# Two attention passes taken by halves of their keys, and the second pass's first rows copied within SBUF

**Profiler page.** How to read it: one execution, slowest core, us unless ns; L and a number is a source line. 1 busy time by engine, 2 the same in 40 slices (tenths; PEclk the granted TensorE clock), 3 DMA queues, 4 the chain that set the end, 5 groups by cost and what they waited for, 6 DMA issues and landing times.

```text
span 848.2 us, 16513 instructions
## 1 busy us (share of the span) xinstructions
PE 821.8 (97%) x6261; PEld 301.9 (36%) x6263; DVE 539.8 (64%) x1426; ACT 773.4 (91%) x869; POOL 169.5 (20%) x370
## 2 busy tenths in 40 slices
PE   8999999999999999999999999999999999999996
PEld 3222323333323433343333433343333343343444
DVE  5265666768857787876663577665654267686656
ACT  5899999999999999999999999999999998899871
POOL 3110000100001601033000511023200254263220
PEclk9899999999999999999999999999999999999998
DMA  6755414142602631262140421321231231062000
GB/s 190 244 171 186 175 39 155 70 138 77 236 26 85 227 137 38 94 229 76 45 143 26 132 94 38 137 88 38 76 124 51 76 113 50 26 199 89 14 14 14
DMA packets 48306, 88.57 MB, mean 104 GB/s; under 512 B 5088, under 2 KB 14432, under 8 KB 48224
## 3 DMA queue, kind: packets, MB, share of 16 engines
q1 hardware_dynamic: 47456, 85.95, 29.8%
q0 software_dynamic: 288, 1.05, 0.4%
q10 hardware_dynamic: 480, 0.48, 0.2%
HBM read 51.03 MB, written 35.65 MB: 102 GB/s over the span
## 4 chain that ended last, share of the span: by engine, by line
PE 78%; ACT 12%; DVE 6%; issue 3%; DMA 0%; ACTq 0%; DVEq 0%
PE ps L998 37%; PE ps L976 22%; ACT probs L820 12%; PE ps L946 6%; PE ps L862 3%; PE ps L953 3%; PE ps L871 3%; PE ps L931 2%; PE ps L1029 1%; DVE th L1406 1%; DVE hT L1407 1%; PE ps L867 1%; PE ps L1037 0%; DVE sums_t L1235 0%; DVE mid_part L1396 0%
## 5 line engine op out<-in xcount | busy, mean ns | idle before, releaser
L820 ACT ACTIVATE probs<-ps 128x1024 f32<-128x1024 f32 x800 | 750.5, 1057 | 47.8 <-PE ps L976 44.8
L998 PE MATMUL ps<-probs,v_st 128*32 128x512 f32 (+3 forms) x3584 | 428.0, 560 | 3.1 <-issue 2.4
L976 PE MATMUL ps<-q_st,k_st 32*128 32x512 f32 (+3 forms) x1792 | 265.9, 460 | 7.1 <-ACT probs L820 6.4
L976 PEld LDWEIGHTS ps<-q_st,k_st 32*128 32x128 f32 x1792 | 120.1, 182 | 280.4 <-ACT probs L820 194.6
L728 POOL TENSOR_SCALAR_AFFINE_SELECT probs<-probs 128x256 f32<-128x256 f32 x256 | 102.8, 424 | 150.7 <-ACT probs L820 148.8
L998 PEld LDWEIGHTS ps<-probs,v_st 128*32 128x32 f32 x3584 | 76.2, 108 | 114.3 <-issue 72.0
L696 POOL COPY v_st<-v_all 128x256 f32<-128x256 f32 (+1 forms) x65 | 29.6, 465 | 366.8 <-PE ps L998 359.6
L1235 DVE STREAM_TRANSPOSE sums_t<-ps 128x512 f32<-128x512 f32 x32 | 22.9, 716 | 46.5 <-PE ps L998 45.9
L1376 DVE COPY mid_qkv<-ps 128x384 f32<-128x384 f32 x32 | 17.9, 558 | 41.5 <-PE ps L946 40.3
L953 PE MATMUL ps<-yTp,w_hid 128*128 128x512 f32 x84 | 30.9, 449 | 3.6 <-DVE gate_sb L1401 2.5
L1376 DVE COPY prep_qkv<-ps 128x384 f32<-128x384 f32 x24 | 13.4, 558 | 28.8 <-PE ps L946 28.4
(11 more groups left out here) (190 smaller groups left out, 640.9 us busy)
## 6 DMA issues: line engine op xcount, KB each, us to landing
k_st<-parts_scratch SPq DMA_DIRECT2D x47, 512.0 KB, 3.5
parts_scratch<-mid_part SPq DMA_DIRECT2D x34, 512.0 KB, 4.4
q_st<-parts_scratch SPq DMA_DIRECT2D x63, 256.0 KB, 3.9
parts_scratch<-prep_part SPq DMA_DIRECT2D x28, 512.0 KB, 5.1
k_st<-parts_scratch SPq DMA_DIRECT2D x16, 256.0 KB, 2.8
xT<-in_xT SPq DMA_DIRECT2D x8, 256.0 KB, 4.4
x_all<-in_x SPq DMA_DIRECT2D x8, 256.0 KB, 5.3
out<-yo SPq DMA_DIRECT2D x7, 256.0 KB, 2.3
```

Source lines behind the costliest of these rows:

```text
L820: nc.scalar.activation(probs[:, k % PS, :, 0:w], slot(k)[:, :, 0:w], ACT.Exp).then_inc(probs_ready, 1)
L976: last_ = mm(slot(k)[:, e, at:at + n], k_st[row, p % KB, kt * P:(kt + 1) * P], q_st[row, p % KB, lo:HALF], start=True, stop=not shifted)
L998: last_ = mm(acc[HR * h:HR * (h + 1), lo:HALF], v_st[:, p % VB, kt, h, :], probs[:, (2 * s + h // 2) % PS, h % 2, at:at + n], start=FIRST[ ...
```

**Timings so far.**

| what | value |
|---|---|
| time, median of 3 runs | 855.15 us |
| the three runs | 855.15, 850.17, 855.26 us |
| span of the profiled execution (its own time is not listed apart) | 848.2 us |
| TensorE matmuls busy | 821.8 us, 97% |
| ScalarE busy | 773.4 us, 91% |
| VectorE busy | 539.8 us, 64% |
| granted TensorE clock, 16 to 20, 20 to 24, 24 to 28 us | 1.00, 0.65, 0.50 of full |
| granted TensorE clock, 28 to 100 us | 1.00 |
| rows of pass 0 from chunk 0's part: 64 KB each, issue to landing | 2.1 to 2.2 us |
| keys of pass 0 from chunk 1's part: 64 KB each, issue to landing | 4.9 us |
| stores of chunk 0's and later parts in the first 70 us: 512 KB each | 4.7 us |

**Reference program.**

```python
qkv = jnp.einsum('bnc,fc->bnf', x, qkv_w)
q, k, v = jnp.split(qkv, 3, axis=-1)
q = l2norm(q)
k = l2norm(k)
...                                  # split into heads
attn = jnp.einsum('bhnd,bhkd->bhnk', q * scale, k * scale)
attn = attn / temperature
attn = jax.nn.softmax(attn, axis=-1)
out = jnp.einsum('bhnk,bhkd->bhnd', attn, v)
```

**Change tried.** The first pair of passes goes through its sixteen steps in another order: pass 0's keys 0 to 511, pass 1's keys 0 to 511, pass 0's keys 512 to 1023, pass 1's keys 512 to 1023. Pass 1's queries and first 512 keys are copied to `q_st` and `k_st` from chunk 0's part within SBUF, by eight more transfers on SyncE's queue. Chunk 0's four stores to the scratch come behind the copies of chunk 1's keys, and pass 1's second 512 keys alone are read back from the scratch, with a semaphore of their own.

```diff
--- before.py
+++ after.py
@@ -65,6 +65,8 @@
     a, z = p, p + 1
     if not layer:
         kts = [[(x, kt)] for x in (a, z) for kt in range(KT)]
+        if not p:
+            kts = [[(x, kt)] for n in range(2) for x in (a, z) for kt in range(n * TC, (n + 1) * TC)]
     elif qh:
         one = lambda x: [[(x, 0)], [(x, 1)], [(x, 5), (x, 7)], [(x, 2)], [(x, 4)], [(x, 3)]]
         kts = one(a) + [[(a, 6), (z, 6)]] + one(z)
@@ -483,7 +485,7 @@
     x_first_in, x_rest_in, head_copied = sem("x_first_in"), sem("x_rest_in"), sem("head_copied")
     pool_consts, flags_made, late_consts = sem("pool_consts"), sem("flags_made"), sem("late_consts")
     rows_in = [sem(f"rows_in{n}") for n in range(KB)]
-    more_rows_in = sem("more_rows_in")
+    more_rows_in, second_rows_in = sem("more_rows_in"), sem("second_rows_in")
     v_in, more_v_in = sem("v_in"), sem("more_v_in")
     scores_ready = sem("scores_ready")
     probs_ready = sem("probs_ready")
@@ -533,10 +535,10 @@
 
         return b * NH2 + (NH2 if layer == 0 else qh + 1)
 
-    def first_rows(eng, u, dst, y):
-
-        part = job["prep"]["part"][0:P // PRODUCTS, u, y % PARTS if u else y // PARTS, :]
-        eng.dma_start(dst[y:P:PRODUCTS, 0, 0:HALF].bitcast(F32), part.bitcast(F32)).then_inc(rows_in[0], 16)
+    def first_rows(eng, p, u, dst, y):
+
+        part = job["prep"]["part"][p * HR:(p + 1) * HR, u, y % PARTS if u else y // PARTS, :]
+        eng.dma_start(dst[y:P:PRODUCTS, p, 0:HALF].bitcast(F32), part.bitcast(F32)).then_inc(rows_in[p], 16)
 
     def parts_sent(eng, name, u, n):
 
@@ -572,7 +574,7 @@
         def load_rows(p):
             layer, b, qh, g = PASSES[p]
             for u in range(2):
-                parts_sent(sp, layer_job[layer], u, 1 if p == 1 and u == 0 else chunks_needed(layer, b, qh))
+                parts_sent(sp, layer_job[layer], u, chunks_needed(layer, b, qh))
             if p >= KB:
 
                 sp.wait_ge(scores_ready, 2 * (LAST_STEP[p - KB] + 1))
@@ -609,16 +611,20 @@
         for u, dst in ((1, k_st), (0, q_st)):
             sp.wait_ge(parts_ready["prep"], 2 - u)
             for y in range(PRODUCTS // 2):
-                first_rows(sp, u, dst, y)
-        store_parts("prep", 0, 1)
-        store_parts("prep", 0, 0)
+                first_rows(sp, 0, u, dst, y)
+        for u, dst in ((1, k_st), (0, q_st)):
+            for y in range(PRODUCTS):
+                first_rows(sp, 1, u, dst, y)
         sp.wait_ge(flags_made, 1)
         far_scores = sp.value_load(far_any[0:1, 0:1], min_val=0, max_val=1)
         sp.wait_ge(parts_ready["prep"], 3)
         for y in range(PRODUCTS):
             sp.dma_start(k_st[y:P:PRODUCTS, 0, HALF:S].bitcast(F32),
                          job["mid"]["part"][0:P // PRODUCTS, 1, y % PARTS, :].bitcast(F32)).then_inc(more_rows_in, 16)
-        load_rows(1)
+        store_parts("prep", 0, 1)
+        store_parts("prep", 0, 0)
+        parts_sent(sp, "prep", 1, 2)
+        rows(1, 1, k_st[:, 1, HALF:S], slice(HALF, S), second_rows_in)
         store_parts("prep", 1, 0)
 
         def shift_rows(p):
@@ -806,7 +812,7 @@
             for u, dst in ((1, k_st), (0, q_st)):
                 act.wait_ge(parts_ready["prep"], 2 - u)
                 for y in range(PRODUCTS // 2, PRODUCTS):
-                    first_rows(act, u, dst, y)
+                    first_rows(act, 0, u, dst, y)
 
         head()
 
@@ -961,11 +967,13 @@
             s, tiles_ = k // 2, STEPS[k // 2][1]
             for p in dict.fromkeys(x[0] for x in tiles_):
                 if k % 2 == 0 and FIRST[p] == s:
-                    pe.wait_ge(rows_in[p % KB], 32 * (p // KB + 1) + (32 * PRODUCTS - 32 if p % KB == 0 else 0))
+                    pe.wait_ge(rows_in[p % KB], 32 * (p // KB + 1) + (32 * PRODUCTS - 32 if p % KB < 2 else 0))
                     if shifted:
                         shifts(p)
             if k % 2 == 0 and tiles_[0][0:2] == (0, TC):
                 pe.wait_ge(more_rows_in, 16 * PRODUCTS)
+            if k % 2 == 0 and tiles_[0][0:2] == (1, TC):
+                pe.wait_ge(second_rows_in, 16)
             if k >= SLOTS:
 
                 pe.wait_ge(probs_ready, k - SLOTS + 1)
@@ -1008,6 +1016,9 @@
                 pe.wait_ge(probs_ready, k)
             if p == 0:
                 pe.wait_ge(more_rows_in, 16 * PRODUCTS)
+            elif p == 1:
+                pe.wait_ge(second_rows_in, 16)
+            if p == 0:
                 pe.wait_ge(pool_consts, POOL_CONSTS + 1)
             for r in range(NR):
                 h, t = divmod(r, TC)
@@ -1388,6 +1399,7 @@
                     dve.wait_ge(more_rows_in, 16 * PRODUCTS)
                 if k == 1 and (name, c) == ("prep", 2):
                     dve.wait_ge(rows_in[0], 32 * PRODUCTS)
+                    dve.wait_ge(rows_in[1], 32 * PRODUCTS)
                 if name == "prep" and k == 0:
                     ch.link(ts(part[:, 0, 0, :], side, tcol, None, ALU.mult))
                     stt(out=part[:, 0, 1, :], in0=side, scalar=tcol, in1=part[:, 0, 0, :].bitcast(F32), op0=ALU.mult,
```

**Predicted.** The prediction took ScalarE's exponentials and the score matmuls feeding them as the bound. From 855.15 us it took 0.2 us for step 4's key wait and 2 us for slower executions: 853 us, range 848 to 857.

**After the run.** About level: a run takes 0.35% less time than it did.

| | before | changed |
|---|---|---|
| executions | 20 | 20 |
| median | 850.51 us | 848.85 us |
| lowest to highest | 849.17 to 855.26 us | 846.93 to 852.03 us |
| mean | 851.98 us | 849.00 us |
| executions at 854 us or more | 8 | 0 |

The ratio of the times is 0.9965, 95% interval [0.9952, 0.9977]: faster by 0.35%, about 3 us. The medians stand 1.66 us apart. The times of before fall into two groups, twelve executions from 849.2 to 851.0 us and eight from 854.3 to 855.3 us, and the upper group has gone. Of the three times that stood ahead of the prediction, two belonged to the upper group. The later batches of the kernel before show the same two groups, but with executions between them too: of 35, eleven took 854 us or more and ten took 851.3 to 853.5 us.

A forecast was written before the change was run, and what follows sets the result against it.

The forecast's parts named there:

- The price of the wait: Step 4's wait for chunk 1's keys: 0.8 us of weight-load idle, mostly behind the sum matmuls, so worth about 0.2 us.
- The start of the sum: Whole kernel before the change: 855.15 us, the time from which the predicted savings of 0.2 and 2 us were subtracted.
- In slower executions those keys may land later still: Chunk 1's keys at step 4: saving their later landing gains 2 us, about half the 5 us between repeats of before.
- The 2.66 us of ScalarE's idle time: ScalarE before 28.76 us: 2.66 us idle, owed to TensorE at half clock, whose work the change does not reduce.
- What is added has slack: SyncE's eight added issues, about 0.6 us each, land before 24 us; step 4 comes at about 29.7 us.
- The rival: Added transfers slow pass 0's last rows, or delayed stores hold back passes 2 and 3: ScalarE idles 4 us more, 859 us.

**Why the prediction was partly wrong.**

**The main cause of the measured outcome** is one wait, taken away by the order of the steps. A step makes the scores of 128 keys for one pass, and the first pass goes through them in order, so that in the kernel before its fifth step, step 4, is the first to read the keys of chunk 1 (keys 512 to 1023). The last of their four copies landed 10.3, 10.5 and 10.6 us after ScalarE's first exponential in three profiled executions with the transfers of the kernel before, while TensorE, at full clock, is ready for step 4 about 8 us after it. The new order puts pass 1's first four steps there, on keys of chunk 0. Two experiments show it from both sides. The kernel before with that wait alone taken away (four steps reading other keys) took 849.19 us, 0.9972 [0.9957, 0.9987] of before; the changed kernel with that wait alone put back took 851.00 us, 0.9993 [0.9975, 1.0011]. The whole change took 848.85 us, 0.9965 [0.9952, 0.9977].

Two terms of the prediction's sum, 855.15 - 0.2 - 2, failed: the price of this wait, and the time that the sum starts from.

**The price of the wait, 0.2 us.** The prediction said that the wait lies mostly behind the sum matmuls, so that it is worth about 0.2 us. That holds for the one execution that was read, and it was taken for every execution. There the clock was at half (1.2 of 2.4 GHz) from 21 to 28 us, TensorE was ready for step 4 only at 29.65 us, and the keys had landed at 29.5 us: two limits ended together. In another execution of the kernel before the clock was at half for some 3 us, and TensorE idled 0.84 us for the keys. At full clock it idled 1.82 us (the changed kernel with the wait put back) and 2.23 us (the changed kernel with the old order). So the term measured 0.8 us in one execution and about 2 us where the clock held, not 0.2 us. From the first exponential to step 4's it took 11.02 us in the profile that was read, 11.10, 10.50 and 11.20 us in the other three, and 8.62 us in the changed kernel. The 2.4 us between the profiles before and after are not this wait's price, as the clock differs too; the two experiments are what ties the gain to the wait.

The times bear this out. The execution that was read had a mean granted clock of 0.991. Seven listed executions of the kernel before with that mean clock took 850.2 to 850.8 us; six such executions of kernels without the wait (the changed kernel, the same with the stores ahead again, the kernel before with the wait taken away) took 850.3 to 850.6 us. A mean does not say where the clock fell, but it looks as if in executions like the one that was read the change gains next to nothing, as the prediction said; its gain lies in the others.

**The start of the sum, 855.15 us.** This was the median of three executions of which two lay in the upper group, the one at 854 us and more; over 20 executions the median was 850.51 us. The profile that was read spans 848.2 us, and the executions listed here took 2.0 to 2.4 us more than their spans, which makes it an execution of about 850.4 us by estimate, one of the lower group. The sum thus took its terms from one group and its start from the other. As a time, 853 us lies 0.3% above what the kernel before took as a rule, while the measured change was 0.35% the other way. As a difference, the forecast of 2.2 us compares with 1.7 us by medians and 3.0 us by means. The measured 848.85 us lies inside the range of 848 to 857 us, near its lower end.

**"In slower executions those keys may land later still: 2 us."** The mean over executions fell from 851.98 to 849.00 us, and the executions at 854 us and more went; they were absent without that wait and came back with it. That the size of 2 us fits is luck: it was half of the spread of three times, and its reason, later keys, was not seen. The landing varied by 0.3 us over the three executions; what varied was when TensorE was ready, 8 us after the first exponential at full clock and 10.4 us in the execution that was read. No execution of the upper group was profiled. What the profiles show is that an idle TensorE at this wait can be followed by a fall of the clock, with eight sum matmuls at 1.93 us in place of 1.06 us in a stretch that feeds ScalarE directly. That this second fall makes the upper group is argued from its mean clock of 0.990 in three kernels, and stays open, as some executions at 850.2 us had 0.991.

**"The 2.66 us of ScalarE's idle time belong to TensorE at half clock; the change takes no work from it."** True of the work, but not a floor under the gain, since the clock need not fall in an execution. With the keys' wait gone, half clock for about 3 us cost 0.9 us (9.54 us from the first exponential to step 4's, against 8.62 us where the clock held). While the wait stood, a fall of the clock was largely hidden behind it: 11.02 us with half clock for 7 us, 11.20 us with none ahead of the wait.

**"What is added has slack."** Right. The eight added copies landed 2.1 to 2.2 us after their issue, the read of pass 1's later keys was issued at 32.41 us (forecast: near 31 us), and up to 65 us TensorE waited for no rows but pass 0's first. The rival (the delayed stores hold back later passes, 859 us) did not come about in the change; but with the stores moved in the kernel before, and pass 1's rows still read from the scratch, TensorE idled 3.12 us for them and the kernel took 854.49 us. The copies within SBUF are what keeps this rival away. For a transfer issued by GpSimd, the Trainium skill's page "DMA: Bandwidth & Descriptors" (section "Anatomy of one DMA — SWDGE (gpsimd) path") gives a fixed part of about 2.0 us, with the time of the bytes on top. The copies here were issued by SyncE and ScalarE, and the traces come near that figure with 2.1 to 2.2 us in all for 64 KB with no large store beside them; they show medians of 3.8 to 5.0 us for the same 64 KB beside the 512 KB stores.

**The parts of the change** are the order of the steps, the copies within SBUF for pass 1, and the stores' place behind the key copies. The order carries the gain, by taking the wait away. The copies let pass 1 start at step 4; that the order without them would lose is argued from the trace of before, where pass 1's rows are issued at 29.25 us and step 4 begins at 29.65 us, and was not run. Copies and stores' place without the new order gave 850.91 us, 0.9983 [0.9965, 1.0002], and TensorE idled 2.23 us for the keys in the profiled execution. The stores' place is not needed, as far as the intervals can tell: with the stores ahead again the kernel took 849.35 us, 0.9971 [0.9954, 0.9989], since chunk 1's keys are wanted four steps later.

**What to carry to other kernels.**

When two limits end at nearly the same moment in a profile, the price of either is near nothing in that execution alone; in another execution of the same kernel one of them may end earlier, and the other then stands bare. So measure from a fixed event (here the first exponential) to the step in question in more than one execution. Here that interval stayed at 11.0 to 11.2 us while the clock did not, which pointed to the transfer, and taking the wait away confirmed it. And where the times of a kernel fall into groups, three executions don't give its baseline: take the groups' shares first, look to which group the profiled execution belongs, and give the forecast as a difference.

**What the hardware showed that was not expected.**

The granted clock's fall in the first 30 us differs between executions of the same instructions: half speed (1.2 of 2.4 GHz) from about 21 to 28 us in one execution of the kernel before, between 24 and 28 us in another. The Trainium skill's page "TensorE: Matmul & The Clock Gate" says (in the section "What's actually happening") that the gate goes by how busy the array has lately been and that its phase at the kernel's start differs from run to run; the two profiles of the same kernel agree with the second in that the fall came about 3 us later in one than in the other.

Waits of TensorE at full clock had different sequels. One of 2.23 us was followed, within 2 us of its beginning, by half clock for about 7 us (0.83 of full from 29 to 30 us, 0.50 from 30 to 36 us); one of 1.82 us was followed by half clock that had ended by 36 us; one of 0.84 us, at 30.1 us, was followed by no fall up to 38 us.
